# Convolution and routing of a convolution and mixture-of-experts block rewritten

### What is the reference?

```python
# x: (4, 512, 16, 32); heads of the convolution run over the 512 = 16 * 32 (h, w) positions,
# time is the 512 channels; expert tokens are (b, h, w), 2048 of them, with 512 channels each
def conv(x, w3, w7, w15, w_mix):
    x_flat = x.reshape(b, l, h * d).transpose(0, 2, 1)
    y = concatenate([causal_dwconv(x_flat, w) for w in (w3, w7, w15)], axis=1)
    y = y.reshape(b, h, 3 * d, l).transpose(0, 3, 1, 2)
    return einsum('blhm,dm->blhd', y, w_mix)

def ffn(t, gate_w, w1, w2, w3):            # 8 experts, top 2, 512 -> 1024 -> 512
    topk_w, topk_idx = top_k(softmax(t @ gate_w.T), 2)      # normalised to sum 1
    h = silu(einsum('nf,efh->enh', t, w1)) * einsum('nf,efh->enh', t, w3)
    return einsum('enf,ne->nf', einsum('enh,ehf->enf', h, w2), full_w)

x = x + conv(layernorm_over_channels(x), w3, w7, w15, w_mix)
t = to_tokens(x)
x = from_tokens(t + ffn(layernorm(t), gate_w, w1, w2, w3))
```

### What was edited?

The arrays are laid out by the host: x as 16 blocks of [128, 4, 128] with the four time steps and 32 columns on the partitions, the taps lagged, the mixing weights repeated, the gate turned, and the expert weights as contiguous units. The convolution runs in 26 steps: the first five heads in three steps of one block each, the other eleven in one step of three blocks. A block of x is normalised for each of the first 16 steps. The moments are taken by VectorE on rows and joined across partitions by a small TensorE product. A token tile is a head's 128 tokens, so that the sums are added to x in its own layout, and only the normalised tokens are turned. Masks, counts, ranks and one-hot rows are made in batches of 8, 4 and 4 tiles, the first two in the loop of the convolution. Stores move to the sync engine, with 512-byte pieces. Units 2 to 5 of the first expert are loaded after the last convolution step.

```diff
+LONG = 5
+STEPS = NS * LONG + NBLK - LONG
+ORDER = (0, 1, 5, 2, 6, 3, 7, 4) + tuple(range(8, NT))
+BATCHES = ((0, 8), (8, 12), (12, NT))
...
+def parts(t):
+    if t < NS * LONG:
+        order, head = (2 - t % NS,), NBLK - 1 - t // NS
+    else:
+        order, head = range(NS), NBLK - 1 - (t - 2 * LONG)
+    return [(*divmod(NS * head + j, NBLK), j) for j in order]
...
         @block.sync
+            for r in range(NBLK):
+                sp.dma_start(XT[r][:], xt[:, r, :, :]).then_inc(x_in[r], 16)
...
+            sp.wait_ge(step_ps, STEPS)
+            sp.wait_ge(wc_lo_out, STEPS)
+            for k in range(2, UNITS):
+                load_unit(0, k)
+            sp.wait_ge(gate_ps, 1)
...
         @block.gpsimd
+            for t in range(WB, STEPS):
+                multiply_taps(t)
...
         @block.scalar
+            def x_normal(r):
+                act.wait_ge(x_scale, r + 1)
+                if r >= 2:
+                    act.wait_ge(x_lo_out, r - 1)
                 for b in range(NB):
+                    ins = act.activation(xs[r % 2][:, b, :], XT[r][:, b, :], ACT.Identity,
+                                         bias=nb[4 + r % 2][:, b:b + 1], scale=rs[4 + r % 2][:, b:b + 1])
+                ins.then_inc(x_norm, 1)
+                act.wait_ge(x_norm, r + 1)
+                act.wait_ge(pads, 1)
+                act.activation(xs_hi[:, r, :, PAD:], xs[r % 2][:], ACT.Copy).then_inc(x_hi_out, 1)
...
+            for t in range(STEPS + 3):
+                if t + 1 < NBLK:
+                    x_deviation(t + 1)
+                    x_normal(t + 1)
+                for n in posts(t - 2):
+                    token_turned(n)
+                for n in posts(t - 1):
+                    deviation(n)
+                for n in posts(t - 1):
+                    normal(n)
+                if t + 2 < STEPS:
+                    wc_high(t + 2)
...
         @block.tensor
+            def x_moments(r):
+                pe.wait_ge(x_spread, r + 1)
+                pe.matmul(B[6 + r % 2][:, 0:NB * NQ * 6], sumq[:], spread[r % 2][:].rearrange("p b q s -> p (b q s)"),
+                          start=True, stop=True).then_inc(x_hop, 1)
...
+            def conv(t, between):
+                pe.wait_ge(x_lo_out, min(t + 1, NBLK))
+                pe.wait_ge(wc_lo_out, t + 1)
...
+            for t in range(STEPS + 3):
...
+                if t + 2 < NBLK:
+                    x_moments(t + 2)
+                for n in posts(t - 3):
+                    logit(n)
+                for n in posts(t - 1):
+                    t_moments(n)
+                for g, (_, stop) in enumerate(BATCHES):
+                    if t == post_step(stop - 1) + 4:
+                        count(g)
...
+                if t < STEPS:
+                    conv(t, turns)
...
         @block.vector
+            def spread_moments(rows, slot):
                 for b in range(NB):
+                    ins = dve.bn_stats(bn6[slot][:, b, :], rows[:, b, :])
                 then_next(ins)
+                shape = [P, NB, NQ, 6]
+                return dve.tensor_tensor(spread[slot][:], bn6[slot][:].unsqueeze(2).broadcast_to(shape),
+                                         maskq[:].unsqueeze(1).unsqueeze(3).broadcast_to(shape), ALU.mult)
+            def join_moments(bank, out_slot):
+                for b in range(NB):
+                    ins = dve.bn_aggr(mv[out_slot][:, b, :], B[bank][:, NQ * 6 * b:NQ * 6 * (b + 1)])
+                return ins
...
+            for t in range(NS * LONG):
+                x_join(t + 1)
+                if t + 2 < NBLK:
+                    x_stats(t + 2)
+                x_scales(t + 1)
+                wc_low(t)
+                x_low(t)
+                for p in ended(t - 2):
+                    if p < LONG - 1:
+                        add_conv(p)
...
+            for t in range(NS * LONG, STEPS + 2):
+                for p in ended(t - 1):
+                    add_conv(p)
+                for n in posts(t - 1):
+                    t_join(n)
+                for n in posts(t):
+                    t_stats(n)
+                for n in posts(t - 1):
+                    t_scales(n)
+                if t + 1 < STEPS:
+                    wc_low(t + 1)
+                for g, (_, stop) in enumerate(BATCHES[:-1]):
+                    if t == post_step(stop - 1) + 3:
                         mask_batch(g)
+                    if t == post_step(stop - 1) + 4:
+                        rank_batch(g)
+                        hot_rows(g)
+                if t == 24:
+                    low_half(dve, 0, 0)
```

More of the change, by code:

```diff
@@ L23 @@
 LAGS = tuple(NQ * -(-(k + NQ - 1) // NQ) for k in TAPS)
+TAP_AT = tuple(NBLK * sum(LAGS[n + 1:]) for n in range(NS))
 PAD = max(LAGS) // NQ - 1
-CHUNKS = NS * max(LAGS) // NQ
 WB = 3
+WC = 2 * LAGS[1] * D + LAGS[2] * D
 XB = 4
-NG = C // P
-NT = NB * NG
+NT = NBLK
 E = 8
@@ L36, with last_step, post_step, posts @@
 EPS_T = 1e-5
[L38 to L49, removed]
-    with ExitStack() as ctx:
-        def sb(name, shape, dt=F32, c=ctx):
-            return c.enter_context(nc.sbuf_tensor(name, shape, dt))
+LONG = 5
+STEPS = NS * LONG + NBLK - LONG
+ORDER = (0, 1, 5, 2, 6, 3, 7, 4) + tuple(range(8, NT))
+BATCHES = ((0, 8), (8, 12), (12, NT))
+KB = 1024
+RAW = (0, 8 * KB)
+W_AT = 16 * KB
+XT_AT = W_AT + 128 * KB
+F_AT = XT_AT + 32 * KB
+K_AT = F_AT + 16 * KB
+HI_SLOT = (0, 1, 2, 3, 4, 14)
+LO_SLOT = (5, 6, 7, 8, 13, 15)
+RAW_SLOT = (9, 10, 11, 12)
+HALO = NB * (PAD + P) * 4
+def last_step(p):
+    return NS * p + NS - 1 if p < LONG else p + 2 * LONG
+def post_step(n):
+    p = ORDER[n]
+    return NS * LONG + p if p < LONG else last_step(p) + 1
+def posts(t):
+    return [n for n in range(NT) if post_step(n) == t]
+def ended(t):
+    return [p for p in range(NBLK) if last_step(p) == t]
+def parts(t):
[4 more added lines that the diff above has]
+    return [(*divmod(NS * head + j, NBLK), j) for j in order]
+def moment_bank(n):
+    return 7 if n < BATCHES[0][1] and n % 2 else 4
+def logit_bank(n):
+    return 6 if BATCHES[1][0] <= n < BATCHES[1][1] else 5
+def columns(t):
+    return sum(LAGS[n] * D for n, _, _ in parts(t))
+def metaformer(nc, xt, taps_d, mix_d, gate_d, units, out):
+    with ExitStack() as ctx:
+        def at(name, byte, shape, dt=F32):
+            with ExitStack() as s:
+                if byte:
+                    s.enter_context(nc.sbuf_tensor(f"under_{name}", [P, byte // 4], F32))
+                return s.enter_context(nc.sbuf_tensor(name, shape, dt))
         def sem(name):
@@ L72, in metaformer @@
[L72 to L140, removed]
@@ L175, in metaformer @@
-        last_lo_out = sem("last_lo_out")
+        rows_of = [out[P * n:P * n + P, :].rearrange("(b d) (q i) -> (d q) b i", b=NB, q=NQ) for n in range(NT)]
+        xn_of = [xn_dram[P * n:P * n + P, :].rearrange("(b d) (q i) -> (d q) b i", b=NB, q=NQ) for n in range(NT)]
+        xs_hi = at("xs_hi", W_AT, [P, NBLK, NB, PAD + P], F32R)
+        xs_lo = at("xs_lo", W_AT + 40 * KB, [P, NBLK, NB, PAD + P], F32R)
+        small_at = W_AT + NBLK * HALO
+        taps = at("taps", small_at, [P, NBLK * sum(LAGS)])
@@ new lines, in metaformer @@
+        h = at("h", F_AT + 12 * KB, [P, 2, 512])
+        xnb = [at(f"xnb{n}", F_AT + 2 * KB * n, [P, NB, P]) for n in range(XB)]
+        h_at = F_AT + 12 * KB
+        over = at("over", h_at, [P, E, 16])
+        upto = at("upto", h_at + 512, [P, E, E])
+        passed = at("passed", h_at + 768, [P, SLOT_TILES, E])
+        te = at("te", h_at + 2112, [P, 3, SLOT_TILES])
+        number, empty = (at(s, h_at + 2624 + 192 * n, [P, SLOT_TILES]) for n, s in enumerate(("number", "empty")))
+        tile_f = at("tile_f", h_at + 3008, [P, 2 * NT])
@@ new lines, in metaformer, with keep @@
+        cursor = [K_AT]
+        def keep(name, shape, dt=F32):
+            size = 4
+            for n in shape[1:]:
+                size *= n
+            t = at(name, cursor[0], shape, dt)
+            cursor[0] += -(-size // 32) * 32
+            return t
+        ident, below, ones, iota, sumq = (keep(n, [P, P]) for n in ("ident", "below", "ones", "iota", "sumq"))
+        maskq = keep("maskq", [P, NQ])
+        eps = keep("eps", [P, 2])
+        thresholds = keep("thresholds", [P, 16])
@@ new lines, in metaformer @@
+        rank8 = keep("rank8", [P, E])
+        earlier = keep("earlier", [P, E, E])
+        tokid = keep("tokid", [P, NT])
+        spare = keep("spare", [P, SLOT_TILES])
+        src_i = keep("src_i", [P, SLOT_TILES], I32)
+        dst_i = keep("dst_i", [P, SLOT_TILES], I32)
+        slot_gate = keep("slot_gate", [P, SLOT_TILES])
+        gather_at = keep("gather_at", [P, 1], I32)
+        add_at = keep("add_at", [P, 1], I32)
+        tile_expert = keep("tile_expert", [1, TILES], I32)
+        tile_last = keep("tile_last", [1, TILES], I32)
@@ new lines, in metaformer @@
+        all_tiles = keep("all_tiles", [1, 1], I32)
+        gateT = keep("gateT", [P, NQ, E])
```

(218 more changed lines are left out.)

629 lines of the change are left out of this document (201 added, 428 removed).

### Where does the old version spend its time?

How to read it: one execution, slowest core, us unless ns; L and a number is a source line. 1 busy time by engine, 2 the same in 40 slices (tenths; PEclk the granted TensorE clock), 3 DMA queues, 4 the chain that set the end, 5 groups by cost and what they waited for, 6 DMA issues and landing times.

```text
span 909.1 us, 12467 instructions
## 1 busy us (share of the span) xinstructions
PE 833.5 (92%) x4009; PEld 693.6 (76%) x4010; DVE 368.0 (40%) x639; ACT 296.7 (33%) x395; POOL 235.0 (26%) x203
## 2 busy tenths in 40 slices
PE   4548999995399999999999999999999999999994
PEld 4437888885378888888888888888888888888883
DVE  4986455255871126113511441351234136126111
ACT  4524342126121144214412531442253144235111
POOL 4364232000011233213321431332143133224121
PEclk9779999996589999999999999999999999999997
DMA  7020110127351228122821372271127228111121
GB/s 188 1 93 1 70 70 24 46 74 281 110 196 35 35 43 292 23 35 69 265 32 26 91 243 35 69 265 28 30 82 252 35 62 272 25 32 23 34 35 23
DMA packets 48432, 82.87 MB, mean 91 GB/s; under 512 B 4376, under 2 KB 12568, under 8 KB 48416
## 3 DMA queue, kind: packets, MB, share of 16 engines
q1 hardware_dynamic: 33792, 54.53, 17.5%
q0 software_dynamic: 8224, 19.40, 11.4%
q10 hardware_dynamic: 6400, 8.73, 2.7%
HBM read 64.57 MB, written 18.09 MB: 91 GB/s over the span
## 4 chain that ended last, share of the span: by engine, by line
PE 86%; DVE 9%; ACT 2%; DMA 1%; issue 1%; ACTq 0%; POOL 0%; POOLq 0%; DVEq 0%
PE bank L713 22%; PE bank L715 22%; PE bank L714 22%; PE bank L614 4%; PE bank L616 4%; PE bank L615 4%; PE bank L729 3%; DVE xs L825 2%; PE bank L707 2%; DVE bn L793 1%; PE bank L683 1%; DVE mom L796 1%; PE bank L673 1%; PE bank L656 1%; DMA taps_nat<-in_L_conv_w 1%
## 5 line engine op out<-in xcount | busy, mean ns | idle before, releaser
L713 PE MATMUL bank<-w_hi,xT_hi 128*128 128x512 f32 x576 | 229.3, 398 | 1.5 <-DVE xT_lo L979 1.5
L715 PE MATMUL bank<-w_hi,xT_lo 128*128 128x512 f32 x576 | 226.1, 392 | 0.0
L714 PE MATMUL bank<-w_lo,xT_hi 128*128 128x512 f32 x576 | 225.2, 391 | 0.0
L1016 DVE TENSOR_TENSOR h<-bank,h 128x512 f32<-128x512 f32 x72 | 49.8, 692 | 301.5 <-PE bank L715 300.0
L713 PEld LDWEIGHTS bank<-w_hi,xT_hi 128*128 128x128 f32 x576 | 108.9, 189 | 23.4 <-DVE xT_lo L979 1.9
L715 PEld LDWEIGHTS bank<-w_hi,xT_lo 128*128 128x128 f32 x576 | 108.7, 189 | 23.6
L714 PEld LDWEIGHTS bank<-w_lo,xT_hi 128*128 128x128 f32 x576 | 109.0, 189 | 21.8
L713 PE MATMUL bank<-w_hi,hT_hi 128*128 128x512 f32 x288 | 118.7, 412 | 0.0
L715 PE MATMUL bank<-w_hi,hT_lo 128*128 128x512 f32 x288 | 112.6, 391 | 0.0
L714 PE MATMUL bank<-w_lo,hT_hi 128*128 128x512 f32 x288 | 112.2, 389 | 0.0
L530 ACT ACTIVATE h<-bank 128x512 f32<-128x512 f32 x72 | 43.0, 598 | 207.5 <-PE bank L715 207.1
(11 more groups left out here) (167 smaller groups left out, 952.7 us busy)
## 6 DMA issues: line engine op xcount, KB each, us to landing
w_raw<-in_L_ffn_w SPq DMA_DIRECT2D x48, 1024.0 KB, 5.6
out_x<-X ACTq DMA_DIRECT2D x17, 256.0 KB, 2.0
xin<-in_x SPq DMA_DIRECT2D x16, 256.0 KB, 4.1
xn_rows<-xnb ACTq DMA_DIRECT2D x16, 256.0 KB, 2.0
xg<-xn_rows,gather_at POOLq DMA_INDIRECT x37, 3.5
out_x<-y,add_at POOLq DMA_INDIRECT x36
taps_nat<-in_L_conv_w ACTq DMA_DIRECT2D x1, 30.0 KB, 5.5
mixw<-in_L_conv_w_mix ACTq DMA_DIRECT2D x1, 12.0 KB
```

The costliest lines, as they stand in the source:

```text
L713: pe.matmul(B[bank][:], stat_hi, hi, start=start, stop=False)
L714: pe.matmul(B[bank][:], stat_hi, lo, start=False, stop=False)
L715: return pe.matmul(B[bank][:], stat_lo, hi, start=False, stop=stop)
L1016: dve.tensor_tensor(h[:, j, :], B[2 * j + 1][:], h[:, j, :], ALU.mult).then_inc(h_out, 1)
```

### How fast was the old version?

| | before |
|---|---|
| median of 3 runs | 913.81 us (912.26 to 913.87) |
| profiled execution | 910.74 us |
| its span | 909.1 us |
| TensorE matmul busy | 833.5 us (92%) |
| VectorE busy | 368.0 us (40%) |
| ScalarE busy | 296.7 us (33%) |
| GpSimd busy | 235.0 us (26%) |
| DMA | 82.87 MB, mean 91 GB/s |

### Faster or slower?

New time over old: 0.9445, so faster.

| | before | after |
|---|---|---|
| median | 913.32 us (4 runs, 912.26 to 913.87) | 861.98 us (4 runs, 861.66 to 864.52) |
| ratio | 1 | 0.9445 (95% interval 0.9425 to 0.9466) |
| profiled execution | 910.74 us | 862.26 us |
| its span | 909.1 us | 860.6 us |
| first convolution matmul starts | 39.8 us | 14.6 us |

A forecast was written before the change was run, and what follows sets the result against it. It took TensorE as busy throughout the convolution and experts but mostly idle in routing; opening minus 58, convolution plus 30, routing minus 11 gave some 875 us, plus 3 for a slow clock: 878 us, range 864 to 893.

The forecast's parts named there:

- the waits added to the convolution: Convolution: 8 us added for VectorE's preparation of x in the first 15 steps, 7 us later for ranks and token moments.
- The opening: Before the first convolution step: only one block of x and a third of a head's taps needed, 15 us instead of 73.
- TensorE's own work in the convolution: Convolution: products about 118 us, with remaining turns, logits and 32 moment products about 145 us, after 14 us of turns dropped.
- The expert stage: Expert tiles after routing: they keep their instructions with TensorE never idle, so no change was counted.
- Routing: After the convolution: two of three rank batches made earlier and a shorter tile queue, about 43 us instead of 54.
- The slow clock in the opening: Opening: 3 us added to the forecast total for a slow clock.
- The way it could have ended slower: First 15 convolution steps: engine hops make each about 7 us instead of 4.3, plus 40 us, about 918 us; slower 0.03.

### Why was the prediction wrong: two thirds of the waits added to the convolution weren't there?

The main cause of the 51.3 us is that x is prepared block by block under the convolution, so that TensorE starts early: with every block of x prepared before the first convolution matmul, and the rest of the new kernel unchanged, it took 902.4 us instead of 862.0, 40.4 us more. Two more parts count: with the dropped turns put back on TensorE the kernel took 878.0 us (16.0 us), and with the ranks made after the last batch, as before, 869.4 us (7.4 us). With all three undone it took 922.7 us, 60.8 us more, against 912.6 us for the kernel before on that chip. That this is 10 us more than before has a likely reason: the kernel before wasn't serial either. It ran 54 of its 480 convolution matmuls, 13 us of work at 0.24 us each, between 39.8 and 71.5 us, while x was still being prepared, and with every block prepared first none can run that early. By this estimate some 27 of the 40.4 us are gain over the kernel before, and 27, 16 and 7 make 50. The estimate wasn't tested, and what the new layouts cost or give by themselves wasn't tried.

- **The opening** was to shrink from 73 to 15 us. Right: the first convolution matmul starts at 14.6 us. But the prediction read 73 us as the time before the first convolution matmul of the old kernel, and that one starts at 39.8 us: three heads were convolved from there on, with gaps, and full use of TensorE began at 74 us. As the mark from which the convolution was counted, 73 us did no harm to the sum.
- **TensorE's own work in the convolution** was priced at 145 us: 118 for the products, and turns, logits and moments of all 16 token tiles; with 3 us for a slow clock that is 148 us. It measured 139.5 us busy, the slow clock included. In this stretch lie the turns of 13 tiles, the logits of 12 and 27 of the 32 moment products, so that some 5.5 us of the 148, by the forecast's own prices, fall outside it. That the dropped turns are paid for in full was right: 128 turns put back lengthened convolution and routing by 17.1 us.
- **The step that failed** is the waits in the convolution, 8 us added for the first 15 steps, because "VectorE needs ... some 4.3 us", and 7 us for ranks and token moments. Of these 15 us TensorE stood idle for 4.8: 0.8 us in the first 15 steps (14.6 to 73.6 us) and 4.1 us after them. The mechanism was the right one to look at, a step is as long as the slower of the two engines, but VectorE's term was mis-sized: it works for 3.20 us in two steps of three and 3.71 us in the third, each below the step of 3.75 us that TensorE sets. The two subtractions of a step had been priced at 1.83 us, from a mean of four of 1152 columns in the old kernel, 1833 ns. Three of those took 1.34 to 1.36 us, and the fourth 3.27 us, while GpSimd was multiplying. In the new kernel the two take 1.42 us together, and the short sums and joins 1.8 us, where 2.5 us had been left for them.
- **What the miss adds up to**: the convolution was forecast at 163 us with its slow clock and came out at 144.3, 18.7 us shorter, 10.2 of them from the waits and 8.5 from TensorE's own work. The expert stage came out 3 us longer than the 657 us left for it, which hid part of that: 878 less 18.7, plus 3, is 862.
- **Routing** was to take 43 us and takes 43.3, which is 13.2 us less than in the old kernel between the same two events (56.5 us). The ranks made early are some 7.4 of them, by the kernel that made them last. That the shorter queue of token tiles gives the rest is read from the traces and wasn't isolated.
- **The slow clock in the opening**, 3 us, was about right: the first dozen matmuls, after 2.5 us in which TensorE waited, come 0.43 us apart and the later ones 0.24, which is 12 times 0.19 = 2.3 us. In the old kernel matmuls came 0.43 us apart between 51.8 and 56.2 us too, also after a wait, and there the granted clock reads 0.50, the level of 1.2 GHz. For the new kernel's stretch it reads 1.00 all the same, so here the intervals tell it and the row doesn't.
- **The way it could have ended slower**, 7 us for each early step, did not come, but the margin is small. With 2.4 us more VectorE work in each of these steps they took 5.8 us on average instead of 3.75, and the kernel 890.4 us; VectorE was then 96% busy, and 5.8 us is its own 3.4 us with the 2.4 us added, so the hops between engines cost almost nothing. Past about 0.4 us more per step, each microsecond of VectorE work is paid 15 times over.

### What carries over to other kernels?

When a preparation is a third of a stage that TensorE fills, cut it into pieces as small as the first step needs and run it one piece ahead: what counted here was each engine's busy time per step, not the sum of the hops. Give the first steps many matmuls per prepared piece; here 15 matmuls of 0.24 us, with a small one, cover 3.4 us of VectorE work (another order of the heads wasn't tried). Before adding a pacing penalty to a forecast, sum the other engine's step from prices of the same size and without contention, and look at the single instructions behind a mean: one of four that had waited made this one a third too high. And look for the first matmul itself before calling a stretch the time ahead of it.

### What did the runs show of the hardware?

A VectorE subtraction of two SBUF tensors that starts while GpSimd is multiplying waits until GpSimd has finished. In the run with more VectorE work, GpSimd ran from 43.64 to 45.28 us; the subtraction of 512 columns that began before it, at 43.48 us, took 0.68 us, and the same one started at 44.20 us ended at 45.84 us, 1.64 us in all. The Trainium skill, "SBUF — State Buffer", section "SBUF: two separate sides", calls the shared pair of ports an exclusive lock, held for the whole instruction by whichever starts first, and counts VectorE instructions with two SBUF inputs among those that need it, against a GpSimd instruction that reads SBUF, as this one does. The trace agrees: the held subtraction ended 0.56 us after GpSimd, and takes 0.68 us alone. An addition with one operand in PSUM isn't held: in the changed kernel one took 0.68 us, as the second of these lines shows, while GpSimd ran from 42.24 to 43.89 us.

```profile
42.08 0.68 DVE L754 TENSOR_TENSOR xs_lo<-xs,xs_hi 128x512 fp32r<-128x512 f32 x1
42.68 0.68 DVE L765 TENSOR_TENSOR XT<-bank,XT 128x512 f32<-128x512 f32 x1
```

The price that misled the forecast is a case of it. In the old kernel one of the four subtractions of 1152 columns started 0.08 us after a GpSimd product, ended 1.22 us after it, and took 3.27 us; the three that met no GpSimd work took 1.34 to 1.36 us, and the new kernel's four took 1350 ns on average. The product and the subtraction, from the trace of the old kernel:

```profile
82.86 2.13 POOL L342 TENSOR_TENSOR wc<-taps,mixT 128x1152 f32<-128x1152 f32 x1 [1.15 <-PE bank L616]
```

```profile
82.94 3.27 DVE L250 TENSOR_TENSOR wc_lo<-wc,wc_hi 128x1152 fp32r<-128x1152 f32 x1 [0.15 <-ACT wc_hi L454]
```
